# The gate of a mixture of experts turned round on four column strips of TensorE

## What was changed

The gate's operands change places. The weights loaded are one group's 8 columns of `wgs`, padded to 32, and the 512 tokens of `hid` move; each of the four groups goes to 32 partitions of its own of one PSUM bank, as partial scores that are not added. All four are issued at chunk 3 in place of one each at chunks 2 to 5. At chunk 5 ScalarE copies the bank to `turned` and adds the bias on the way, TensorE turns the four 128x128 pieces, and VectorE's first step of the routing adds the four partial scores of each expert (a reduction over 4 of 128 values) where it had added the bias to 32 values. In the tail the three stand one behind another.

```
-        wgs = sb("wgs", [P, KH, E], F32, one)
+        wgs = sb("wgs", [P, KH, WG], F32, one)      # WG = 32
+        gbias = sb("gbias", [P, 1], F32, one)
...
+            def gate_copy(r):                       # ScalarE
+                act.wait_ge(part_gate_done, r + 1)
+                act.activation(turned[:], ps[:, PB, :], ACT.Identity, bias=gbias[:]).then_inc(gate_turned, 1)
...
-            def body(b, s):
+            def body(b, s, gated=True):
                 for c in range(NC):
                     behind(b - 1, 1 - s, c)
+                    if gated and c == 5:
+                        gate_copy(b - 2)
                     split_hi(b, c)
...
             ln_hi2(1, 1)                            # tail
+            gate_copy(NB - 1)
             hidden_hi(0, 0)
...
+                parts = ps[:, GB, :].rearrange("p (t k e) -> p t e k", t=BT, k=KH)[:, :, 0:E, :]
                 if c == 7:                          # VectorE, route
                     dve.wait_ge(gate_done, r + 1)
-                    nc.vector.tensor_tensor(lg[:], four, bgb[:].unsqueeze(1).to_broadcast([P, BT, E]),
-                                            ALU.add).then_inc(lg_done, 1)
+                    nc.vector.tensor_reduce(lg[:], parts, AX_X, ALU.add).then_inc(lg_done, 1)
...
-                if 2 <= c < 2 + KH:                 # TensorE, gate_and_count
-                    h = c - 2
+                if c == 3:
                     pe.wait_ge(w_in, 16 * 4)
-
-                    pe.wait_ge(gelu_done, r * KH + (h + 1))
+                    pe.wait_ge(gelu_done, r * KH + KH)
+                    for h in range(KH):
+                        last = nc.tensor.matmul(ps[h * WG:(h + 1) * WG, PB, :], wgs[:, h, :], hid[:, h, :],
+                                                start=True, stop=True)
+                    last.then_inc(part_gate_done, 1)
+                if c == 5:
+                    pe.wait_ge(gate_turned, r + 1)
                     for t in range(BT):
-                        last = nc.tensor.matmul(ps[:, GB, t * E:(t + 1) * E], hid[:, h, t * P:(t + 1) * P],
-                                                wgs[:, h, :], start=(h == 0 and t == 0), stop=(h == KH - 1),
-                                                skip_group_check=True)
-                    if h == KH - 1:
-                        last.then_inc(gate_done, 1)
+                        last = nc.tensor.transpose(ps[:, GB, t * P:(t + 1) * P], turned[:, t * P:(t + 1) * P], ident)
+                    last.then_inc(gate_done, 1)
```

More of the change, by code:

```diff
@@ L55 @@
 RING = 6
+WG = 32
 EARLY = (N - 2 * BN - E * (P - 1)) // P // 24 * 24
@@ L88, in bass_gnn_moe_kernel @@
         H2B, YB, T2B = 0, 4, 6
+        PB = HB + 1
         cst = sb("cst", [P, C_LEN])
@@ L133, in bass_gnn_moe_kernel @@
         w12s = sb("w12s", [P, 2 * D], F32, one)
-        wgs = sb("wgs", [P, KH, E], F32, one)
+        wgs = sb("wgs", [P, KH, WG], F32, one)
+        gbias = sb("gbias", [P, 1], F32, one)
         gbb = sb("gbb", [P, D], F32, one)
-        bgb = sb("bgb", [P, E], F32, one)
         tok = sb("tok", [P, N // P], I32, one)
@@ L192, in bass_gnn_moe_kernel @@
         xh_done, xl_done, h_done, gelu_done = sem("xh_done"), sem("xl_done"), sem("h_done"), sem("gelu_done")
-        gate_done, lg_done, mx_done, df_done = sem("gate_done"), sem("lg_done"), sem("mx_done"), sem("df_done")
+        part_gate_done, gate_turned, gate_done, lg_done, mx_done, df_done = sem("part_gate_done"), sem("gate_turned"), sem("gate_done"), sem("lg_done"), sem("mx_done"), sem("df_done")
         ex_done, less_done, cand_done, first_done = sem("ex_done"), sem("less_done"), sem("cand_done"), sem("first_done")
@@ L248, in _ @@
                     sp.dma_start(b1c[:], b1).then_inc(w_in, 16)
-                    sp.dma_start(bgb[:], bg.partition_broadcast(P)).then_inc(w_in, 16)
+                    sp.dma_start(gbias[:], bg).then_inc(w_in, 16)
                     sp.dma_start(wgs[:].rearrange("p k e -> p (k e)"), wg).then_inc(w_in, 16)
@@ L400, in behind @@
                     gelu(q, 3)
-            def body(b, s):
+            def gate_copy(r):
+                act.wait_ge(part_gate_done, r + 1)
+                act.activation(turned[:], ps[:, PB, :], ACT.Identity, bias=gbias[:]).then_inc(gate_turned, 1)
+            def body(b, s, gated=True):
                 for c in range(NC):
                     behind(b - 1, 1 - s, c)
+                    if gated and c == 5:
+                        gate_copy(b - 2)
                     split_hi(b, c)
-            body(1, 1)
+            body(1, 1, gated=False)
             with act.Fori(1, NB // 2) as i:
@@ L431, in _ @@
                 behind(NB - 1, (NB - 1) % 2, c)
+                if c == 5:
+                    gate_copy(NB - 2)
                 if c == 2:
@@ L973, in gate_and_count @@
             def gate_and_count(r, c):
-                if 2 <= c < 2 + KH:
-                    h = c - 2
+                if c == 3:
                     pe.wait_ge(w_in, 16 * 4)
-                    pe.wait_ge(gelu_done, r * KH + (h + 1))
-                    for t in range(BT):
-                        last = nc.tensor.matmul(ps[:, GB, t * E:(t + 1) * E], hid[:, h, t * P:(t + 1) * P],
-                                                wgs[:, h, :], start=(h == 0 and t == 0), stop=(h == KH - 1),
-                                                skip_group_check=True)
-                    if h == KH - 1:
-                        last.then_inc(gate_done, 1)
+                    pe.wait_ge(gelu_done, r * KH + KH)
[3 more added lines that the diff above has]
+                    last.then_inc(part_gate_done, 1)
+                if c == 5:
+                    pe.wait_ge(gate_turned, r + 1)
+                    for t in range(BT):
+                        last = nc.tensor.transpose(ps[:, GB, t * P:(t + 1) * P], turned[:, t * P:(t + 1) * P], ident)
+                    last.then_inc(gate_done, 1)
                 if c == 11:
@@ L1141 @@
         "b1": a["L0_ffn_b1"].reshape(KH, P).T,
-        "wg": a["L0_ffn_Wg"].reshape(KH, P, E).transpose(1, 0, 2).reshape(P, KH * E),
-        "bg": a["L0_ffn_bg"],
+        "wg": np.pad(a["L0_ffn_Wg"].reshape(KH, P, E).transpose(1, 0, 2), ((0, 0), (0, 0), (0, WG - E))).reshape(P, KH * WG),
+        "bg": np.pad(a["L0_ffn_bg"], (0, P - E)).reshape(P, 1),
         "wd": a["L0_ffn_Wd"].reshape(E, KH, P, D).transpose(2, 1, 0, 3).reshape(P, KH * E * D),
```

## The program it belongs to

```
def layernorm(x): return (x - mean(x)) / sqrt(var(x) + 1e-5)

# x 8192x128, adj 8192x8192, all float32
z = concat([layernorm(x), adj @ layernorm(x)], -1) @ W          # 256x128
x = x + relu(z + bias)
H = gelu(layernorm(x) @ W1 + b1)                                # 8192x512
probs = softmax(H @ Wg + bg)                                    # 8192x8, the gate
e = argmax(probs)                                               # one expert for each token
x = x + probs[e] * (H @ Wd[e] + bd[e])
```

## Baseline

| | |
|---|---|
| median of three executions | 1050.44 us |
| profiled execution | 1049.32 us, its span 1047.5 us |
| TensorE busy (matmul) | 1004.4 us, 96% |
| VectorE busy | 858.6 us, 82% |
| ScalarE busy | 765.2 us, 73% |
| chain that ended last | TensorE 86% of the span, the gate's line L982 5% |
| 300 to 880 us | TensorE busy 575.49 of 580 us, granted clock 1.00 |
| usual distance of starts of two products `ps<-hi,zh`, 512 columns | 0.23 us |

### Profiler output for the unedited kernel

The page is one execution under the profiler, slowest core; times in us unless marked ns, Lnnn a source line. Parts: engine busy times, 40 slices in busy tenths (PEclk is TensorE's granted clock), DMA queues, the critical chain, the costliest instruction groups (busy, mean ns, idle before and its releaser), DMA issues.

```text
span 1047.5 us, 18090 instructions
## 1 busy us (share of the span) xinstructions
PE 1004.4 (96%) x5376; PEld 853.4 (81%) x5377; DVE 858.6 (82%) x1434; ACT 765.2 (73%) x1029; POOL 386.4 (37%) x446
## 2 busy tenths in 40 slices
PE   5989999999999999999999999999999997999994
PEld 4777788888888888888888888888888886999994
DVE  4778888888888888888887878788888887798884
ACT  6787786777777777777777777776767684667773
POOL 5772204141414141414141414142323235655554
PEclk9999999999999999999999999999999997999997
DMA  8756898989898989898989898999899883222220
GB/s 314 235 208 237 354 362 314 363 311 353 323 367 313 365 312 365 313 347 331 354 323 353 321 345 324 345 333 353 323 336 344 324 324 101 58 83 71 72 63 20
DMA packets 58960, 294.74 MB, mean 281 GB/s; under 512 B 8857, under 2 KB 19484, under 8 KB 26032
## 3 DMA queue, kind: packets, MB, share of 16 engines
q1 hardware_dynamic: 54432, 285.76, 74.5%
q0 software_dynamic: 4352, 8.53, 2.3%
q10 hardware_dynamic: 144, 0.07, 0.0%
HBM read 285.19 MB, written 9.65 MB: 281 GB/s over the span
## 4 chain that ended last, share of the span: by engine, by line
PE 86%; POOL 6%; DVE 4%; issue 2%; DMA 1%; ACT 1%; POOLq 0%; DVEq 0%; SPq 0%
PE ps L907 25%; PE ps L909 24%; PE ps L908 24%; PE ps L982 5%; PE ps L1043 4%; POOL ms L833 1%; POOL rs L845 1%; PE ps L1044 1%; DVE st L475 1%; POOL md L834 1%; PE ps L1045 1%; PE ps L925 1%; PE ps L934 1%; PE ps L1015 1%; PE ps L960 1%
## 5 line engine op out<-in xcount | busy, mean ns | idle before, releaser
L468 DVE TENSOR_TENSOR lo<-raw,hi 128x1024 fp32r<-128x1024 f32 x512 | 615.4, 1222 | 99.8 <-ACT hi L321 79.4
L321 ACT CAST hi<-raw 128x1024 fp32r<-128x1024 f32 x512 | 533.8, 1053 | 192.6 <-PE ps L909 191.8
L907 PE MATMUL ps<-hi,zh 128*128 128x512 f32 x1024 | 409.6, 400 | 8.8 <-DVE lo L468 8.8
L909 PE MATMUL ps<-hi,zl 128*128 128x512 f32 x1024 | 400.0, 391 | 0.0
L908 PE MATMUL ps<-lo,zh 128*128 128x512 f32 x1024 | 398.9, 390 | 0.0
L907 PEld LDWEIGHTS ps<-hi,zh 128*128 128x128 f32 x1024 | 192.4, 188 | 51.6 <-issue 12.9
L909 PEld LDWEIGHTS ps<-hi,zl 128*128 128x128 f32 x1024 | 192.2, 188 | 42.3
L908 PEld LDWEIGHTS ps<-lo,zh 128*128 128x128 f32 x1024 | 192.6, 188 | 37.3
L833 POOL TENSOR_TENSOR ms<-st 128x4 f32<-128x4 f32 x32 | 31.5, 984 | 350.6 <-DVE st L475 347.1
L858 POOL DMA_INDIRECT buckets<-rows,slot x64 | 66.4, 1038 | 191.4 <-DVE slot L617 175.4
L849 POOL TENSOR_TENSOR ex<-cst,df 128x32 f32<-128x32 f32 x16 | 86.9, 5428 | 47.2 <-DVE df L584 47.2
(11 more groups left out here) (113 smaller groups left out, 922.6 us busy)
## 6 DMA issues: line engine op xcount, KB each, us to landing
raw<-in_adj SPq DMA_DIRECT2D x256, 1024.0 KB, 5.2
xg<-in_x SPq DMA_DIRECT2D x32, 256.0 KB, 4.8
rows<-buckets SPq DMA_DIRECT2D x72, 66.0 KB
wdraw<-in_wd SPq DMA_DIRECT2D x1, 2048.0 KB, 8.1
out<-o,ids POOLq DMA_INDIRECT x72
buckets<-rows,slot POOLq DMA_INDIRECT x64, 5.0
buckets<-padrows SPq DMA_DIRECT2D x9, 66.0 KB
bdb<-in_bd SPq DMA_DIRECT2D x1, 512.0 KB, 3.3
```

The costliest lines, as they stand in the source:

```text
L321: act.copy(hi[:, j % HL, :], raw[:, c % RAW, h, :]).then_inc(hi_done, 1)
L468: nc.vector.tensor_tensor(lo[:, j % HL, :], raw[:, c % RAW, h, :], hi[:, j % HL, :].bitcast(F32), ALU.subtract).then_inc(lo_done, 1)
L907: nc.tensor.matmul(dst, ah, bh, start=start, stop=False)
L909: return nc.tensor.matmul(dst, al, bh, start=False, stop=stop)
```

## Forecast, written ahead of the run

TensorE was taken to bound the kernel: a gate goes from 3.6 to 2.8 us, 13 us over sixteen gates, less about 1 us in the tail, net 12 us. Forecast 1037 us, range 1015 to 1057.

## Measured

Run time went down by 2.3%.

The kernel after takes 1026.69 us (median of four, 1026.14 to 1027.39) against 1050.18 us before beside it: ratio 0.9772, 95% interval 0.9753 to 0.9791. It is faster by 23.5 us. No sum used it.)

A forecast was written before the change was run, and what follows sets the result against it.

The forecast's parts named there:

- The direction and its reason: Whole kernel: faster by over 0.3%, chance 0.73, because TensorE is the bound and time taken from its queue comes off the end.
- the cost of the products on the strips: Gate on TensorE: four products as eight passes, five slots of 0.43 us in place of eight, 2.15 us a gate.
- only neighbours overlap: Gate's passes on TensorE: they go in order, a strip's second pass needs the same strip, so five slots, 2.15 us.
- the case of two slots: Gate on TensorE: all four strips overlap together, a gate costs 1.5 us and the kernel takes 1017 us.
- 16 gates at their full worth: All sixteen gates on TensorE: each saves 0.8 us, 2.8 against 3.6, making 13 us.
- ScalarE's copy: ScalarE, two chunks behind the gate's products: some 0.6 us, should end well before TensorE asks for it.
- the last gate's copy: Tail: nothing lies between the last gate's products and transposes, so the copy is waited for, about 1 us lost.
- VectorE's reduction: VectorE's first routing step: reads 128 values a partition for 32, a tenth of a microsecond more.
- The transposes: Gate on TensorE: four transposes take 0.44 us, with 0.2 us allowed for entering and leaving.
- The pass: Gate's f32 products on TensorE: one pass of 512 columns takes 0.43 us, doubled from 0.21 for 256.
- The other side that the prediction named: Gate on TensorE: strips don't overlap, 4.0 us a gate against 3.6, 1057 us; slower by over 0.3% had chance 0.21.

## Looking back

### Why the prediction was right, and too small

The prediction said 1037 us, faster by 13 where 23.5 was measured, because in this stretch TensorE is the bound and what leaves its queue leaves the time. The direction and its reason were right.

**The main cause.** The four products of a gate run at the same time on four column strips of TensorE (32 of its 128 columns each). Each is f32 and has two passes of 512 columns, and one pass lasts 0.43 us. With all four groups put on one strip the eight passes took 3.55 us and the kernel 1058.84 us, above the 1050.7 before; with two strips 1.84 us and 1032.58; with four 1.00 us and 1026.69. So turning the gate round is by itself a loss of 8 us, and the overlap brings 32, after the 5.5 us that a new wait takes from it (below). On the strips and in the transposes a gate costs TensorE 1.5 us where the sixteen small products had cost 3.6. The Trainium skill, page "TensorE: Matmul & The Clock Gate", section "Part 3: Packing small matmuls — row/col tiling", gives 2.38x for three column tiles with 512 columns. The 3.55 / 1.00 for four of this case agrees in kind.

**The step that failed.** The term that was mis-sized is the cost of the products on the strips, put at 2.15 us and measured at 1.00. The prediction let only neighbours overlap: it took the two passes of one product to stand one behind the other in a queue that starts in order, so that the next strip's first pass runs beside this one's second, five slots, 2.15 us. The trace has two slots: four passes start within 0.02 us, and the other four 0.45 us later, within 0.02 us again. That the order in the program doesn't hold a strip back was then shown with two strips: served by turns or first both products of one and then both of the other, the passes took 1.84 and 1.85 us, where a queue in strict order would need seven slots of 0.43, 3.0 us, for the second. The same section of the Trainium skill has matmuls start and end in strict order of the program; by the times of these two runs products on different strips are not held to it. What does this stays open, in TensorE or on the way to it, since the records don't name the strip.

**Where the rest of the gain went.** The prediction also named the case of two slots, with 1.5 us a gate and 1017 us. The gate did cost that, and the time was 1026.7. Two things are between. First, it counted 16 gates at their full worth. 14 lie in blocks where TensorE is the bound; two lie behind the main loop, and the stretch there is not 4 us shorter but 176.7 us for 176.1. At the first of them TensorE has to wait for ScalarE's normalised rows `xn` in either kernel. Before:
```profile
880.21 1.12 PE L925 MATMUL ps<-cst,xn 128*128 128x128 f32 x4 [4.72 <-ACT xn L379]
```

After, with TensorE's waits for ScalarE's copy (total, times, longest) from the page of waits:
```profile
857.77 1.11 PE L936 MATMUL ps<-cst,xn 128*128 128x128 f32 x4 [3.07 <-ACT xn L381]
PE ps L997 <- ACT turned L406: 3.5, 2, 2.7
```

The copy stands behind 3.9 us of other casts on ScalarE there, TensorE waits 2.7 us for it and 3.1 us for `xn`, and these products start 9.2 us after the main loop's last, where it was 9.0: what the gate saved became wait. At the last gate the copy is waited for 0.8 us, and TensorE is still 1.1 us ahead (2.36 us to the next product for 3.49). But the next stretch takes 14.9 us where it took 12.5, and in it VectorE waits 1.26 us for GpSimd's exponentials, which it did not before. That this wait is the reason is read from the trace and was not tried. The prediction had put 1 us for the last gate's copy and nothing for the rest.

Second, a new wait. In each block VectorE gives the norm's statistics to GpSimd, whose nine small steps last 6.7 us (6.5 before), and asks for the result two chunks later. Before, two of the gate's quarters lay in between and gave GpSimd time: VectorE waited 1.21 us, and its `lo` was in time for TensorE. With the gate shorter VectorE asks 1.6 us earlier in the block, while the statistics go out only 0.9 us earlier. It waits 2.07 us, its `lo` is late and TensorE loses 0.39 us a block, 14 x 0.39 = 5.5 us. With the result taken one chunk later the blocks went from 49.67 to 49.29 us and the kernel to 1019.65. With one or two strips the wait cost nothing either, since the gate was longer; so it is a cost of the speed, not of the copy. The two together, 4 and 5.5 us, are the distance from 1017 to 1026.7.

**What held.** ScalarE's copy is 0.69 us and, in the blocks, ends long before TensorE turns its result: TensorE never waited for it there, and ScalarE was idle for TensorE behind it. VectorE's reduction takes 0.29 us for 0.19. The transposes take 0.35 us and 0.08 behind them for the 0.44 that were put in. The pass was put at 0.43 us from the 0.21 of 256 columns, and one strip measured 0.43. The other side that the prediction named, no overlap at all and 1057 us, is what one strip gave: 1058.84.

### What to carry to other kernels

Where a matrix product has few output columns (8 here) and the large operand is loaded as weights to move only these through, load the small operand and give each part of the contraction 32 partitions of PSUM: four strips did in 1.00 us what one did in 3.55, and the turn without the strips was a loss. Here all of them stood together in the queue, and with two strips their order among each other was worth nothing (1.84 and 1.85 us); whether they would overlap with other products in between was not tried. When a stage in front of a long chain on another engine gets shorter, look at each place that was set at a fixed distance from it: here a hand-over had to be taken one chunk later, and that gave 7.0 us on top of 23.5.

### What the runs showed of the hardware that was not expected

Products on different column strips do not wait for each other in the order of the program: in the order 0, 0, 1, 1 eight passes took 1.85 us where strict order would take seven slots, 3.0 us, and the starts came in pairs 0.01 us apart.

An f32 product is dear: on one strip one with 512 columns kept the queue 3.55 / 4 = 0.89 us, where the main loop's products of 512 columns of rounded (fp32r) values start 0.23 us apart.

Most steps of 128x4 on GpSimd have two durations. In the kernel after, 463 to 472 us:
```profile
464.67 1.10 POOL L844 TENSOR_TENSOR ms<-st 128x4 f32<-128x4 f32 x1 [18.05 <-DVE st L486]
465.73 1.18 POOL L845 TENSOR_TENSOR md<-st 128x4 f32<-128x4 f32 x1
466.86 1.20 POOL L846 TENSOR_TENSOR vs<-st 128x4 f32<-128x4 f32 x1
468.14 1.28 POOL L848 TENSOR_TENSOR md<-md 128x4 f32<-128x4 f32 x1
469.37 0.20 POOL L849 TENSOR_TENSOR ve<-vs,cst 128x4 f32<-128x4 f32 x1
469.64 0.20 POOL L851 TENSOR_TENSOR md<-md,cst 128x4 f32<-128x4 f32 x1
...
470.35 1.04 POOL L856 TENSOR_TENSOR rs<-ve,cst 128x4 f32<-128x4 f32 x1
```

The first four lie beside VectorE's unbroken run of `lo` from 464.50 to 469.36 us and take 1.10 to 1.28 us; the two behind them, while VectorE waits, take 0.20. It holds over the whole traces: of the 256 steps other than `rs`, 80 in the kernel before and 76 in the kernel after took over 1 us, each of them began while a `lo` ran, and each ended 0.05 to 0.07 us after a `lo` did; the others took at most 0.26 us, and none began under a `lo`. The last step, `rs`, is another operation and takes 1.01 to 1.04 us either way. So the chain that VectorE waits for is made long by VectorE's own work. This is read from the times alone and was not tried by a run.
